# Side products of an attention kernel: in every step, or two or three at a time in every second step

## The diff under test

`spread` gets a parameter `pairs`. In the slots of passes 0 to 6 it is 1: the step of each side product is rounded down to an even distance from the first of the slot. All products of a slot then stand in steps 0, 2, ..., 12 of it and none in the steps between. The order of the products, the products themselves and the banks they use stay as they were; the products at the end of a pass and the whole eighth pass keep their steps.

```diff
-    def spread(h, a, todo, room, least=0.0):
+    def spread(h, a, todo, room, least=0.0, pairs=0):
         whole = max(least, sum(n * cost.get(name[0], 1.0) for name, n in todo))
         spent = 0.0
...
                 j = a + int(room * spent / whole)
+                j -= (j - a) % 2 * pairs
                 lo, _ = runs.get(j, (m, m))
...
-            spread(h, SLOT * g + 1, todo, SLOT - 1, SLOT - 1)
+            spread(h, SLOT * g + 1, todo, SLOT - 1, SLOT - 1, 1)
```

## The program it belongs to

```python
def _layernorm(x): return (x - mean(x)) / sqrt(var(x) + 1e-5)
# x: (2, 8192, 1024), 16 heads of 64
qkv = layernorm(x) @ w_qkv
q, k = rope(q), rope(k)
attn = softmax(q @ k^T * 64 ** -0.5)
x = x + (attn @ v) @ w_proj + b_proj
# 8 experts of rank 64, the two best are chosen by row 0 of each batch
y = layernorm(x)
mid = einsum('blh,erh->belr', y, A)
out = x + y + einsum('be,belh->blh', gates(y[:, 0]), einsum('belr,ehr->belh', mid, Bw))
```

## Baseline

| | before |
|---|---|
| median of 3 runs | 2446.6 us (2444.37 to 2499.75) |
| span of the profiled execution | 2446.8 us (core 1; the cores take 2439.2 to 2446.8) |
| ScalarE (ACT) busy | 2301.2 us, 94% |
| of that the exponentials of the steps, 2048 of them | 2084.2 us |
| TensorE (PE) busy | 2256.9 us, 92% |
| VectorE (DVE) busy | 752.4 us, 31% |
| GpSimd (POOL) busy | 486.8 us, 20% |
| ACT idle before those exponentials, after scores of PE | 31.6 us |

### One profiled run, no edit

One profiled execution on the slowest core, in us unless ns is written; L12 is line 12 of the kernel. 1 busy time (PEld: TensorE's weight loads), 2 busy tenths in 40 slices (PEclk: granted clock), 3 DMA queues, 4 the chain that ended last, 5 costly groups with the idle time before them and its releaser, 6 DMA issues.

```text
span 2446.8 us, 68126 instructions; the slowest of 8 cores (2439.2 to 2446.8 us)
## 1 busy us (share of the span) xinstructions
PE 2256.9 (92%) x25937; PEld 1135.4 (46%) x25937; DVE 752.4 (31%) x1701; ACT 2301.2 (94%) x2433; POOL 486.8 (20%) x395
## 2 busy tenths in 40 slices
PE   5998999999999999999999999999999889898998
PEld 2444444444444444444444444444444445444444
DVE  5885322223222322132222322232213212134425
ACT  6987999999999999999999999999999999998982
POOL 2221311122111211131112211121113113112020
PEclk9999999999999999999999999999999999999999
DMA  8997443334333433324332432333334432200012
GB/s 253 272 276 221 132 139 119 101 96 132 117 103 94 133 120 111 109 84 156 110 110 82 138 126 92 88 108 119 120 122 121 154 105 82 51 27 27 36 36 104
DMA packets 101073, 289.18 MB, mean 118 GB/s; under 512 B 26507, under 2 KB 34829, under 8 KB 83734
## 3 DMA queue, kind: packets, MB, share of 16 engines
q1 hardware_dynamic: 96438, 265.43, 33.6%
q0 software_dynamic: 4320, 19.40, 3.6%
HBM read 255.20 MB, written 40.08 MB: 121 GB/s over the span
## 4 chain that ended last, share of the span: by engine, by line
ACT 45%; PE 39%; issue 11%; DVE 2%; ACTq 1%; DMA 1%; SPq 0%; POOL 0%; DVEq 0%; POOLq 0%
ACT PT L1746 42%; PE O L831 12%; PE S L811 11%; PE PR L694 4%; PE VP L739 2%; PE PR L1000 2%; PE PR L850 1%; ACT PT L1639 1%; PE PR L884 1%; DMA x<-xb 1%; ACTq L433 1%; ACT xg L1663 1%; PE PR L703 1%; PE PTX L730 1%; DVE t L1204 1%
## 5 line engine op out<-in xcount | busy, mean ns | idle before, releaser
L1746 ACT ACTIVATE PT<-S,Mb 128x1024 bf16<-128x1024 f32 x2048 | 2084.2, 1173 | 35.9 <-PE S L814 31.6
L811 PE MATMUL S<-Qb,Kb 64*128 64x512 bf16 x2048 | 778.4, 380 | 110.3 <-ACT PT L1746 79.5
L831 PE MATMUL O<-Vb,PT 128*128 128x65 bf16 x16384 | 855.7, 195 | 3.5 <-DVE oqm L1328 2.5
L831 PEld LDWEIGHTS O<-Vb,PT 128*128 128x128 bf16 x16384 | 612.6, 98 | 463.9 <-issue 463.9
L814 PE MATMUL S<-Qb,Kb 64*128 64x512 bf16 x2048 | 795.2, 388 | 0.0
L598 POOL TENSOR_TENSOR t<-sh,sin 128x512 f32<-128x512 f32 x160 | 203.1, 1269 | 1491.0 <-DVE sh L1198 1469.2
L811 PEld LDWEIGHTS S<-Qb,Kb 64*128 64x128 bf16 x2048 | 189.4, 93 | 605.2 <-issue 585.1
L694 PE MATMUL PR<-xg,wkq 128*128 128x512 bf16 x1280 | 428.5, 383 | 1.8 <-ACT xg L1663 1.3
L1198 DVE LOAD_MASK_SELECT sh<-PR x160 | 2.2, 14 | 811.0 <-PE PR L694 802.4
L1000 PE MATMUL PR<-wp_s,xg 128*128 128x256 bf16 x1024 | 183.2, 272 | 16.1 <-DVE t L1204 15.8
L814 PEld LDWEIGHTS S<-Qb,Kb 64*128 64x128 bf16 x2048 | 189.7, 93 | 0.0
(11 more groups left out here) (172 smaller groups left out, 1167.2 us busy)
## 6 DMA issues: line engine op xcount, KB each, us to landing
xg<-xscr SPq DMA_DIRECT2D x112, 1024.0 KB, 6.1
x<-xb SPq DMA_DIRECT2D x64, 512.0 KB, 6.8
cos<-cosK SPq DMA_DIRECT2D x112, 256.0 KB, 5.5
sin<-sinK SPq DMA_DIRECT2D x112, 256.0 KB, 5.6
xscr<-xg SPq DMA_DIRECT2D x16, 1024.0 KB, 6.5
Vb<-vscr SPq DMA_DIRECT2D x28, 520.0 KB, 8.0
xres<-xb POOLq DMA_DIRECT2D x16, 512.0 KB, 3.9
out<-xp SPq DMA_DIRECT2D x16, 512.0 KB, 2.6
```

What stands on the lines that cost most here:

```text
L811: e.matmul(s[:, 0:512], k[0:64, kt * 128:(kt + 1) * 128], q[0:64, qc * 512:(qc + 1) * 512], start=True, stop=True, tile_position=(0, 0))
L831: i = e.matmul(OA[ab][:, j * 65:(j + 1) * 65], PT[J % 4][:, ab * 512 + j * 128: ab * 512 + (j + 1) * 128], Vb[h % 2][:, kt * VW + ab * 65: ...
L1746: e.activation(out=PT[J % 4][:], in_=S[J % 2][:], func=AF.Exp, bias=Mb[h % 2][:, qc:qc + 1], scale=LAM).then_inc(exp_done, 1)
```

## On the chip

Change in run time: +2.6%.

The changed kernel takes 2509.7 us (median; 2507.2 at best) against 2446.4 before: 1.0257 times as long, 95% interval 1.0240 to 1.0274, or 63 us more. Ratios here leave disturbed runs out, so a median can lie a little above what its ratio gives. The span of the profiled execution grew by 59.5 us, to 2506.3 us on core 3.

The account below looks back on a forecast made before the run. The prediction took ScalarE to set the pace through the first seven passes. It summed 2446.6 + 22 (waits for shared banks) + 6 (unevenness) - 4 (fewer switches) = about 2470 us, range 2450 to 2490.

Parts of the forecast that it names:

- The first cause: V's first product in the last K product's step, 20 slots: ScalarE loses about 1.9 us each instead of 0.8, +22 us.
- The step that failed outright: Pairs with three K products take 2.01 us, what two exponentials need; score banks hide most unevenness, about 200 pairs, +6 us.
- its companion: Merging two groups of products into one saves some switching in the fullest slots, perhaps -4 us.
- The gain from fewer switches: In the fullest slots, merging two groups into one saves some switching, perhaps -4 us.
- The strongest way to the other side: Drained banks elsewhere and fewer switches return small lags of nearly all full slots; 20 waits grow under 0.3 us: 2438 us.

## Afterwards

### Why the prediction was wrong

It forecast a loss of 1% (2470 us, "within 2%" at 0.90), and the kernel lost 2.6% (2509.7 us against 2446.4). The direction was right; the size was wrong by a factor of nearly three, in two terms. The loss has two causes of nearly equal size: in 20 slots TensorE stands still before V until a bank is drained (+32 us), and in the other 92 slots single steps have become longer than a loop of two engines over two score buffers allows (+28 us). "Lost" below is the time beyond 1.007 us, ScalarE's own pace, for each exponential.

**The first cause was named, and its term came out too small.** In 20 slots rounding down to even steps puts the first V product into the same step as the last K product, whose PSUM bank it takes, so TensorE stands still until VectorE has drained it. The prediction gave this 1.1 us more than before each, 22 us. Paired in those 20 slots alone, the kernel took 2478.7 us, +32 us; with pairs everywhere and only the last K product of those slots moved one pair earlier it took 2473.1 us, 37 us less than the 2509.7 of the full change. By the starts of the exponentials the 20 slots lose 50.4 us instead of 18.9, 1.6 us more each. Compared with the runs that move only the last K product away from V, in the changed kernel and in the kernel before, those 1.6 us are about 0.7 for the longer wait (1.4 us lost where it was 0.7), 0.4 for the oversized steps of the same slots and 0.4 for the clock (estimates, from means over eight cores). So the wait alone was priced too high and the two other parts were left out; that 22 came as near to 31.5 as it did is in part luck. Of the clock: behind 47 of 160 such waits TensorE, which had stood still for 1.34 or 1.70 us, was granted 1.2 GHz instead of 2.4 for about 3.4 us; slots with such a drop lost 3.5 us on average, those without 2.1. In one case ScalarE stood idle for a further 1.04 us, in another for 0.94.

**The step that failed outright: "the two score banks hide most of the unevenness; I allow 0.03 us for about 200 such pairs, +6 us."** It compared the mean of a pair (2.01 us) with two exponentials. But with two score buffers, scores wait for the end of the exponential two steps back, so there is also a round trip over three periods: exponential 1.11, 0.14 to the scores, the step, 0.54 to the next exponential, in 3.02 us. It leaves 1.23 us for a single step that begins right behind an exponential. Two K products (1.11 us) fit; three (1.33) lose about 0.13 a pair, four (1.54) about 0.3, the norm of K beside two K products (1.42) 0.20, and beside two V products (1.31) 0.15. The norm of Q beside two V products (1.20) fits and lost nothing. With pairs everywhere but in the 20 slots the kernel took 2474.4 us, +28 us, where this term with its companion gave +2. Grouping only the 31 emptiest slots of the kernel before by two cost 6.6 us, nearly all in 20 steps with the norm of K beside V (five of them with a wait for VectorE too), and grouping the same slots by three, with more rest behind each group, 18.6 us: the largest step decides, not the mean. The rows for it were in hand: a wait of 0.26 us on TensorE in a light step is not slack that a step of any length may use.

**The gain from fewer switches (-4 us) did not show.** The fullest slots were among the losers: their steps hold three or four K products. Steps with no, one, two, three and four K products last 0.69, 0.90, 1.11, 1.33 and 1.54 us on TensorE: the first product of a group costs no more than the next, so for K products there is nothing to save by merging groups.

The strongest way to the other side, waits growing by under 0.3 us and lags given back, happened in neither half.

How exponentials overlap is near what the Trainium skill has: "ScalarE: Activation LUTs", section "What ACT_TABLE_LOAD costs", has an activation with one pointer operand at 280 ns + 0.833 ns an element, which makes an estimate of 1133 ns at 1024 elements, and lets neighbours overlap by about 93 ns, so about 1.04 us a step; the trace here has 1129 ns mean and a pace of 1.007 us, and the trace decides.

The clock dropped after short stands: the granted clock was 0.51 of full speed over 3.5 us behind a stand of 1.34 us. "TensorE: Matmul & The Clock Gate" of the Trainium skill, section "A second HAM failure mode: psum-queue depth-cycling", says that frequent small idles between groups of matmuls can make the clock swing between its two levels; this trace agrees, though only 47 of the 160 waits of V were followed by a drop, and no run shows what tells them from the rest.

### What to carry to other kernels

In a loop of two engines over two buffers, work out the round trip (here three periods less exponential, hand-overs and the start of the scores): it is a limit on the single step, and the mean load per pair does not show it. When products move between steps, list which of them share a bank and how many steps lie between the last product of the one and the first of the other; with no, one and two steps between, the wait cost about 1.8 (0.4 of it the clock), 0.7 and 0 us here. And read the busy time of back-to-back instructions together with their mean: a longer union with a shorter mean is lost time that no idle column shows.

### What the runs showed of the hardware

- TensorE's granted clock fell from 2.4 to 1.2 GHz within dense work for about 3.4 us at a time, five to ten times a core in the changed kernel's first seven passes against none to two before. Of the 61 drops on its eight cores 47 came behind a stand of 1.34 or 1.70 us, the other 14 behind one of 0.61 or 1.07 us. The longer ones had one more often: 21 of 32 stands of 1.70 us and 26 of 128 of 1.34. The cores of the changed kernel differ:

```profile
core 0: 2492.1 us, clock 0.994
...
core 3: 2506.3 us, clock 0.988
```

  Core 0 had five drops in these passes, core 3 eight and core 1 (2504.5 us) ten. At 1.1 to 1.5 us a drop, five more drops make about half of the 12 us between cores 0 and 1 (an estimate). The mean clock does not count drops alone: core 3 was also granted 1.2 GHz for 20.5 us at the turn to the eighth pass, core 0 for 6.8.
- ScalarE's exponential (1.10 to 1.22 us in the changed kernel) starts before its neighbour has ended; back to back they run at 1.007 us. A start that is 0.1 us late only uses up this overlap, so it shows as busy time and not as idle.
